# A vision-transformer layer on eight cores: inputs laid out as the on-chip tiles are, short pieces turned as whole runs, new orders

## The chip, the cores and the metric

One Trainium2 chip, all 8 of its cores. Each core computes 8 of the 64 images, with one program and no traffic between cores. The metric is the device time of the slowest core, in microseconds; the median of three runs of the kernel before is 552.05 us. How the host arranges its arrays before the launch is not part of the time.

## The reference

```
h = tok(x)                                 # 197 tokens of 192 per image
h = h + attn(layernorm(h))                 # 8 heads of 96, bias by distance
h = h + ffn(layernorm(h))                  # 12 heads of 64, gated

tok:  p = patches of 16 x 16 x 3 = 768 pixels, 196 of them
      tokens = p @ W.T + b;  class token ahead;  + pos_embed
attn: q, k, v = x @ w_q, x @ w_k, x @ w_v
      softmax(q k^T * 96^-0.5 + bias[clip(j - i)]) v @ w_o
      bias = rel_emb summed over its 96 values, by distance, clipped at 99
ffn:  q, k, v = x @ qkv_w + qkv_b;  q, k layer-normalised by head, w and b
      softmax(q k^T * 64^-0.5) v, times the head's gate
      gates: softmax(x wg0), softmax(x wg1), top 2 of softmax(x wg)
      concatenated heads @ proj_w + proj_b
```

All in 32-bit floats. Layer normalisation has no weights of its own except for the heads of the second attention.

## The kernel before

**Tiling.** An image's 197 tokens lie in two tiles of 99 and 98 rows. Behind the first attention the tokens of all images follow one another in 13 "runs" of 128 rows (the last two have 99 and 98), so the second layer's products are made by run. One image thus lies in two or three pieces of runs; `pieces(img)` gives run, first row, length and place in the image.

**Who does what.** TensorE: the embedding (`embed`, L950, 6 products of 128 pixels a tile, two instructions each), transposes of the normalised rows (L957, L958, L966), q, k and v of both layers in five products of split operands (L980, L1057), scores (L1101 first attention, L1112 second), transposes of the probabilities (L1123), the mix with the values (L1138, L1149), the output product (L1074), the projection (L991), and the transposes of the second layer's q and k (`ft`, L1067). ScalarE: exponentials, copies out of PSUM, high halves of the splits. VectorE: maxes, reciprocals, low halves, sums, normalisation. GpSimd: multiplication by the reciprocals (`scale`), powers, and zeroing at the start. SP issues every DMA.

**Order.** Nothing is scheduled at run time: five word lists, `PE_WORK`, `ACT_WORK`, `DVE_WORK`, `POOL_WORK`, `SP_WORK`, hold the order of each engine's work, item by item: `tok:0.1` is image 0, tile 1; `score:a3.2` is the score of the first attention, image 3, head 2; `f` is the second attention. Each engine walks its list, and semaphores keep the dependences. `HEAD_ORDER` is the order of the heads over all images.

**The start.** `load_tok` brings the patch weights as rows of 768 into the room of `dist`; TensorE turns them with 16 transposes (L934), ScalarE and VectorE copy them out (L1178, L1366, L1370). `load_x` (L755) has six DMAs an image: three channels, twice, the second time 8 pixels further on. A partition then holds half a pixel row of a patch, 96 partitions are used, and `x_thirds` (L1302, ScalarE) copies what is beyond column 6 of each 8 into the 32 partitions left, so that the six products have 128 pixels each. The weights of the first layer come by head, in rows of 96 values (384 bytes); `w1_high` and `w1_low` split them (L1188, L1414). `sum_distances`, `turn_rel` and `extend_distances` make one row of the bias per head; `write_distances` writes it 16 times to HBM and `read_distances` (L806) reads it back shifted, row by row, in seven DMAs. The first `maxes` (L1607) needs it. `warm_up` runs products of the identity (L925).

**SP's waits.** `load_x` of an image waits until the embedding of the one before is made; `load_h`, `load_v`, `store` wait for what they move. What stands behind a waiting item waits too.

**ft.** For each image and each pair of heads j, q and k are turned piece by piece: for a piece of n rows that starts at row `row` of its run, the instruction reads rows 0 to row + n and writes that many columns; the columns ahead of the piece are garbage that the piece before overwrites.

```
for k in (1, 0):
    for t, row, n, at in pieces(img):
        a = k * V_W + j * 128
        to = k * SEQ + at - row + FT_LEAD[img]
        ins = nc.tensor.transpose(bank[:, to:to + row + n], qk2[0:row + n, IN_RING[t], a:a + 128],
                                  ident[0:row + n, 0:row + n])
```

The pieces by image (run, first row, rows): 0: (0, 0, 128) (1, 0, 69); 1: (1, 69, 59) (2, 0, 128) (3, 0, 10); 2: (3, 10, 118) (4, 0, 79); 3: (4, 79, 49) (5, 0, 128) (6, 0, 20); 4: (6, 20, 108) (7, 0, 89); 5: (7, 89, 39) (8, 0, 128) (9, 0, 30); 6: (9, 30, 98) (10, 0, 99); 7: (11, 0, 99) (12, 0, 98).

Of the kernel before, what the change touches and what calls it, by code (L numbers as in the profile page):

```python
# [137 lines left out]
turn_p:a1.0 score:a1.5 v1:1.1 turn_p:a1.1 v1:1.2 score:a1.6 v1:1.3 x2t:0.0 turn_p:a1.2 score:a1.7 mix:a1.0
turn_p:a1.3 mix:a1.1 turn_p:a1.4 qk2:0.0 turn_p:a1.5 x1t:2.0 mix:a1.2 qk2:0.1 mix:a1.3 qk2:0.2 mix:a1.4
turn_p:a1.6 mix:a1.5 turn_p:a1.7 v2:0.0 v1:2.0 mix:a1.6 mix:a1.7 v2:0.1 qk1:2.0 out:1.0 qk1:2.1 out:2.0 v1:2.1  # L140
qk1:2.2 score:a2.0 tok:3.0 x2t:1.0 score:a2.1 tok:3.1 qk2:1.0 qk2:1.1 turn_p:a2.0 qk2:1.2 qk1:2.3 v1:2.2
score:a2.2 v2:1.0 qk1:2.4 v2:1.1 score:a2.3 x2t:2.0 v1:2.3 turn_p:a2.1 score:a2.4 qk2:2.0 score:a2.5 mix:a2.0
qk1:2.5 qk2:2.1 turn_p:a2.2 score:a2.6 mix:a2.1 turn_p:a2.3 ft:0.0 score:a2.7 tok:4.0 turn_p:a2.4 score:f0.0
turn_p:a2.5 mix:a2.2 ft:0.1 qk2:2.2 mix:a2.3 ft:0.2 v2:2.0 mix:a2.4 score:f0.2 turn_p:a2.6 mix:a2.5 turn_p:a2.7
v2:2.1 mix:a2.6 turn_p:f0.0 ft:0.3 x1t:3.0 score:f0.4 turn_p:f0.1 mix:a2.7 tok:4.1 ft:0.4 turn_p:f0.2 score:f0.6
ft:0.5 out:3.0 turn_p:f0.3 v1:3.0 qk1:3.0 qk1:3.1 mix:f0.0 mix:f0.2 score:f0.8 x2t:3.0 turn_p:f0.4 turn_p:f0.5
v1:3.1 qk2:3.0 v2:3.0 turn_p:f0.6 score:a3.0 qk2:3.1 qk1:3.2 turn_p:f0.7 v2:3.1 score:f0.10 mix:f0.4 turn_p:f0.8
qk2:3.2 v1:3.2 turn_p:f0.9 score:a3.1 qk1:3.3 turn_p:a3.0 score:a3.2 v1:3.3 qk1:3.4 turn_p:f0.10 mix:f0.6
mix:f0.8 turn_p:f0.11 qk1:3.5 score:a3.3 score:a3.4 tok:5.0 ft:1.0 score:a3.5 turn_p:a3.1 mix:a3.0 score:a3.6
mix:f0.10 turn_p:a3.2 score:a3.7 turn_p:a3.3 mix:a3.1 tok:5.1 x1t:4.0 turn_p:a3.4 mix:a3.2 mix:a3.3 score:f1.0  # L150
ft:1.1 proj:0.0 turn_p:a3.5 mix:a3.4 ft:1.2 score:f1.2 turn_p:a3.6 turn_p:a3.7 mix:a3.5 v1:4.0 mix:a3.6 mix:a3.7
ft:1.3 turn_p:f1.0 score:f1.4 turn_p:f1.1 out:4.0 ft:1.4 score:f1.6 ft:1.5 turn_p:f1.2 out:5.0 x2t:4.0
# [1658 lines left out]
```

## Time and profile before

| | |
|---|---|
| median of 3 runs (lowest, highest) | 552.05 us (551.34, 552.75) |
| the profiled execution: its time | 550.05 us |
| its span on the slowest core (core 1) | 548.3 us |
| spans of the eight cores | 544.5 to 548.3 us |
| mean granted TensorE clock of the cores | 0.981 to 0.988 |
| busy: TensorE, ScalarE, VectorE, GpSimd | 526.2, 413.0, 335.7, 239.2 us |
| moved by DMA | 31.21 MB in 31785 packets |

The profiled execution is one run; its slowest core's span is 1.75 us shorter than its time, and the time lies 2.0 us under the median. A matmul's duration in the profile includes its way through the array and overlaps the next one, so what an instruction costs in a full queue is the distance between two starts. "PEld" is the weight load of a matmul; it runs beside the matmul ahead of it. The granted clock is 1.00 at 2.4 GHz and 0.50 at 1.2 GHz.

### The profile page before, as it was taken

What the parts mean: (1) busy time and instruction counts of PE and PEld (TensorE: products, weight loads), DVE (VectorE), ACT (ScalarE), POOL (GpSimd) and SP (SyncE); (2) the same over time, 40 slices, a digit from 0 to 9 for tenths busy, and PEclk for the clock granted to TensorE, in tenths of its full rate; (3) what the DMA queues carried; (4) which work ended last, traced back from release to release, by engine and by line L of the source; (5) the groups of instructions that cost most, each with busy time, mean ns of one, the idle gap of its engine ahead of it and who ended that gap; (6) DMA issues with size and microseconds to landing.
All of it is one profiled execution on the core that took longest, in us unless ns stands there. A gap on an engine that the chain in (4) does not pass through costs nothing.

```text
span 548.3 us, 11887 instructions; the slowest of 8 cores (544.5 to 548.3 us)
## 1 busy us (share of the span) xinstructions
PE 526.2 (96%) x3777; PEld 462.6 (84%) x3777; DVE 335.7 (61%) x1183; ACT 413.0 (75%) x1338; POOL 239.2 (44%) x250
## 2 busy tenths in 40 slices
PE   5768999999999999999999999999999999999897
PEld 5767999999998888889998888898888987787676
DVE  1461548567767665656558564567657654888762
ACT  2435888766986888876787887768787898777884
POOL 5020744334455524353436542246642633756652
PEclk9768999999999999999999999999999999999999
...
DMA packets 31785, 31.21 MB, mean 57 GB/s; under 512 B 9727, under 2 KB 28185, under 8 KB 31531
## 3 DMA queue, kind: packets, MB, share of 16 engines
...
## 4 chain that ended last, share of the span: by engine, by line
PE 88%; ACT 3%; DVE 3%; SPq 3%; issue 1%; DMA 1%; POOL 0%; POOLq 0%; ACTq 0%; DVEq 0%
PE bank_q L980 17%; PE bank_t L1123 11%; PE bank_q L1057 10%; PE bank_s L1101 8%; PE bank_c L1138 7%; PE bank_s L1112 7%; PE bank_c L1149 6%; PE bank_q L1067 5%; PE bank_q L950 5%; PE bank_q L1074 5%; PE bank_q L991 4%; SPq L781 1%; DMA h<-in_L_tok_class_token 1%; ACT prob L1262 1%; SPq L755 1%
## 5 line engine op out<-in xcount | busy, mean ns | idle before, releaser
L1745 POOL TENSOR_TENSOR prob<-prob,rec 99x394 f32<-99x394 f32 x160 | 140.6, 882 | 226.1 <-DVE rec L1625 114.4
L1262 ACT ACTIVATE prob<-bank_s,negmax 99x197 f32<-99x197 f32 x192 | 79.4, 427 | 13.3 <-DVE negmax L1615 11.6
L1272 ACT ACTIVATE probt<-bank_t 99x396 f32<-99x396 f32 x160 | 77.7, 501 | 11.2 <-PE bank_t L1123 7.0
L1123 PEld LDWEIGHTS bank_t<-ident,prob 99*99 99x99 f32 x640 | 71.9, 166 | 14.1 <-issue 8.2
L1123 PE MATMUL bank_t<-ident,prob 99*99 99x99 f32 x640 | 82.3, 256 | 1.3 <-POOL prob L1745 0.7
L1615 DVE TENSOR_REDUCE negmax<-bank_s 99x2 f32<-99x394 f32 x96 | 52.5, 564 | 36.1 <-PE bank_s L1112 35.2
L1739 POOL TENSOR_TENSOR ss<-ss,eps_pow 128x12 f32<-128x12 f32 (+2 forms) x26 | 60.6, 2333 | 19.2 <-DVE ss L1527 19.0
L1607 DVE CUSTOM_DVE_ANT_0 prob<-bank_s,dist 99x197 f32<-99x197 f32 x128 | 41.1, 360 | 39.1 <-PE bank_s L1101 15.8
L1262 ACT ACTIVATE prob<-prob,negmax 99x197 f32<-99x197 f32 x128 | 57.3, 453 | 8.9 <-DVE negmax L1607 8.7
L1250 ACT ACTIVATE turned_qk<-bank_q,aff 128x197 f32<-128x197 f32 x96 | 44.3, 517 | 15.6 <-PE bank_q L1067 12.8
L1138 PE MATMUL bank_c<-probt,values 99*96 99x198 f32 (+1 forms) x256 | 51.7, 332 | 0.0
L980 PE MATMUL bank_q<-w_lo_a,xh 128*99 128x384 f32 (+7 forms) x97 | 43.0, 443 | 4.0 <-DVE xh L1477 2.3
L1234 ACT ACTIVATE qkt<-bank_q 96x396 f32<-96x396 f32 x48 | 23.8, 495 | 28.3 <-PE bank_q L1057 19.9
L1112 PE MATMUL bank_s<-turned_qk 64*99 64x198 f32 x384 | 44.0, 347 | 1.0 <-ACT turned_qk L1250 1.0
L950 PE MATMUL bank_q<-wtok,ximg 128*99 128x192 f32 (+1 forms) x192 | 37.6, 350 | 6.4 <-ACT ximg L1302 6.1
L950 PEld LDWEIGHTS bank_q<-wtok,ximg 128*99 128x99 f32 (+1 forms) x192 | 35.6, 259 | 7.7 <-issue 6.6
L1101 PE MATMUL bank_s<-qkt 96*99 96x198 f32 x192 | 40.9, 336 | 0.1
L1138 PEld LDWEIGHTS bank_c<-probt,values 99*96 99x96 f32 (+1 forms) x256 | 38.9, 163 | 2.2 <-ACT probt L1272 0.3
L1149 PE MATMUL bank_c<-probt,values 98*64 98x198 f32 (+1 forms) x384 | 39.6, 339 | 0.3 <-ACT probt L1272 0.3
L1262 ACT ACTIVATION_READ_ACCUMULATOR prob<-bank_s,negmax 99x1 f32 x192 | 39.8, 207 | 0.0
L1112 PEld LDWEIGHTS bank_s<-turned_qk 64*99 64x99 f32 x384 | 28.3, 161 | 10.2 <-issue 5.6
L1067 PE MATMUL bank_q<-ident,qk 128*128 128x128 f32 (+4 forms) x228 | 36.2, 265 | 0.3 <-DVE v2s L1511 0.3
...
## 6 DMA issues: line engine op xcount, KB each, us to landing
...
```

The costliest lines, as they stand in the source:

```text
L950: ins = nc.tensor.matmul(bank[0:KEYS[r], 0:DIM], cols, wtok[:, w, :], start=(w == 0), stop=(w == TOK_W - 1))
L980: ins = nc.tensor.matmul(bank_out, a[:, at], b[:, cols], start=(i == 0), stop=(i == len(tt) - 1))
L1067: ins = nc.tensor.transpose(bank[:, to:to + row + n], qk2[0:row + n, IN_RING[t], a:a + 128], ident[0:row + n, 0:row + n])
L1101: ins = nc.tensor.matmul(bank_s[n % BANKS_S][0:ROWS, r * COLS:(r + 1) * COLS], q[:, TILE_AT[r]], k, start=True, stop=True)
L1112: ins = nc.tensor.matmul(bank_s[(n + a) % BANKS_S][0:ROWS, r * COLS:(r + 1) * COLS], qk[rows, 0, TILE_AT[r]], qk[rows, 1, :], start=True, ...
L1123: ins = nc.tensor.transpose(bank_t[n % BANKS_T][0:ROWS, kt_ * COLS + r * ROWS:kt_ * COLS + (r + 1) * ROWS], prob[n % 4][:, r, TILE_AT[kt_] ...
L1138: ins = nc.tensor.matmul(context_of(head.unit, slice(0, AD)), v1[0:keys, kt_, head.i * AD:(head.i + 1) * AD], probt[n % PROBTS][0:keys, kt ...
L1149: ins = nc.tensor.matmul(context_of(head.unit, slice(a * FD, (a + 1) * FD)), v2[head.img % 2][0:keys, kt_, f * FD:(f + 1) * FD], probt[(n ...
L1262: ins = nc.scalar.activation(prob[n % 4][:, r, 0:SEQ], a, ACT.Exp, bias=negmax[n % 4][:, r:r + 1], scale=-1.0 if head.att else 1.0, accum_ ...
L1272: nc.scalar.activation(probt[n % PROBTS][:, :, :].rearrange("p a n -> p (a n)"), bank_t[n % BANKS_T][0:ROWS, 0:2 * COLS], ACT.Copy).then_i ...
L1739: nc.gpsimd.tensor_tensor(b, a, eps_pow[0:rows, 0:n], ALU.pow).then_inc(done, 1)
L1745: nc.gpsimd.tensor_tensor(pr, pr, rec[n % 4][:, :].unsqueeze(2).to_broadcast([ROWS, TILES, SEQ]), ALU.mult).then_inc(s_prob, 1)
```

## The change

1. The host lays every input out as the on-chip tile that receives it (`laid_out`), and each load is one DMA of long rows (for the first layer's weights two, for the table of distances three). The pixels of an image come as 128 partitions of 196 x 6 values; the patch weights come turned. The 16 transposes of the weights, their copies, `x_thirds`, the six warm-up products behind the transposes and their semaphores are gone. Class token, bias and positions come as two whole tiles. SP waits for one count of 16 where it was 96 for an image.
2. In `ft` the pieces with `row + n <= 64` (the last pieces of images 1, 3 and 5, of 10, 20 and 30 rows) are turned as whole runs of 128 rows with a rotated identity, which puts the n wanted columns last, and ahead of the other pieces, which overwrite the rest. The identity gets 30 more columns.
3. All five lists and `HEAD_ORDER` are new. TensorE's gets three items `keep_warm`, of four products of the identity each, ahead of turn_p:f6.2, f6.10 and f7.0. `POOL`'s exponent tile is one column that is broadcast; three small tiles are one.

```diff
+TURNED_AROUND = max([n for img in range(IMAGES) for _, row, n, _ in pieces(img) if not row and n <= 64])
+def turning(img):
+    return sorted(pieces(img), key=lambda piece: piece[1] or piece[2] > 64)
...
-tok:0.0 tok:0.1 warm_up2:0.0 x1t:0.0 turn_rel:0.0 v1:0.0 qk1:0.0 qk1:0.1 v1:0.1 qk1:0.2 warm_up3:0.0 score:a0.0
-v1:0.2 qk1:0.3 score:a0.1 v1:0.3 tok:1.0 qk1:0.4 score:a0.2 score:a0.3 qk1:0.5 turn_p:a0.0 score:a0.4 score:a0.5
...
+warm_up2:0.0 tok:0.0 tok:0.1 turn_rel:0.0 x1t:0.0 tok:1.0 warm_up3:0.0 v1:0.0 qk1:0.0 v1:0.1 v1:0.2 v1:0.3
+qk1:0.1 score:a0.0 qk1:0.2 qk1:0.3 score:a0.1 qk1:0.4 score:a0.2 qk1:0.5 score:a0.3 turn_p:a0.0 score:a0.4
...
-x_thirds:0.0 w1_high:0.0 w1_high:0.1 split_hi1:0.0 w1_high:0.2 qk_copy:0.0 qk_copy:0.1 qk_copy:0.2 v_copy:0.0
...
-w1_low:0.0 positions:0.0 new_h:0.0 new_h:0.1 normalise1:0.0 sum_distances:0.0 sum_distances:0.1 w1_low:0.1
-split_lo1:0.0 extend_distances:0.0 w1_low:0.2 v_copy:0.0 head_means:0.0 v_copy:0.1 maxes:a0.0 maxes:a0.1
...
+positions:0.0 new_h:0.0 sum_distances:0.0 new_h:0.1 sum_distances:0.1 extend_distances:0.0 normalise1:0.0
+w1_low:0.0 split_lo1:0.0 w1_low:0.1 w1_low:0.2 new_h:1.0 v_copy:0.0 v_copy:0.1 head_means:0.0 maxes:a0.0
...
-first_tok:0.0 load_x:0.0 first_wq:0.0 first_wv:0.0 first_pos:0.0 first_rel:0.0 first_wk:0.0 load_w2:0.0
-write_distances:0.0 load_x:1.0 read_distances:0.0 move_h:0.0 load_w2:0.1 load_wo:0.0 load_wp:0.0 move_h:1.0
...
+first_tok:0.0 load_x:0.0 first_pos:0.0 first_rel:0.0 first_wv:0.0 load_x:1.0 first_wq:0.0 first_wk:0.0
+move_h:0.0 write_distances:0.0 load_w2:0.0 read_distances:0.0 load_w2:0.1 load_x:2.0 move_h:1.0 load_wp:0.0
...
-                for g in range(2):
-                    for c in range(CHANNELS):
-                        part = slice(2 * c * PATCH + g, 2 * (c + 1) * PATCH, 2)
-                        w = SIDE - g * PW
-                        sp.dma_start(ximg[part, :, 0:w], x_rows[img, c, :, :, g * PW:SIDE]).then_inc(s_x, 16)
+                sp.dma_start(ximg[:, TOK_W:], x[img, :, :]).then_inc(s_x, 16)
...
                     for k in (1, 0):
-                        for t, row, n, at in pieces(img):
-                            a = k * V_W + j * 128
-                            to = k * SEQ + at - row + FT_LEAD[img]
-                            ins = nc.tensor.transpose(bank[:, to:to + row + n], qk2[0:row + n, IN_RING[t], a:a + 128],
-                                                      ident[0:row + n, 0:row + n])
+                        for t, row, n, at in turning(img):
+                            a, rows = k * V_W + j * 128, row + n
+                            to, turn = k * SEQ + FT_LEAD[img] + at - row, ident[0:rows, 0:rows]
+                            if row + n <= 64:
+                                rows = RUN
+                                to, turn = to + n - RUN, ident[:, n:n + RUN]
+                            ins = nc.tensor.transpose(bank[:, to:to + rows], qk2[0:rows, IN_RING[t], a:a + 128], turn)
...
+            def keep_warm(n):
+                after(pe, s_pte, n + 1 - BANKS_T)
+                for _ in range(KEEP_WARM):
+                    nc.tensor.matmul(bank_t[n % BANKS_T][:, 0:128], ident[:, 0:128], ident[:, 0:128],
+                                     start=True, stop=True)
...
-            def x_thirds(img):
-                act.wait_ge(s_x, (img + 1) * (2 * CHANNELS * 16))
...
+    pixels = a["x"].reshape(ALL_IMAGES, CHANNELS, GRID, PATCH, GRID, PATCH).transpose(0, 2, 4, 1, 3, 5)
+    pixels = pixels.reshape(ALL_IMAGES, PATCHES, TOK_W, 128).transpose(0, 3, 1, 2)
```

## Rows read from the trace of the kernel before

**Rows 1.** The page: span, busy times, granted clock in 40 slices (tenths).

```profile
span 548.3 us, 11887 instructions; the slowest of 8 cores (544.5 to 548.3 us)
...
PE 526.2 (96%) x3777; PEld 462.6 (84%) x3777; DVE 335.7 (61%) x1183; ACT 413.0 (75%) x1338; POOL 239.2 (44%) x250
...
PEclk9768999999999999999999999999999999999999
```

**Rows 2.** Windows of the start: length, busy of PE, PEld, DVE, ACT, POOL; clock, DMA, GB/s.

```profile
8.85:14.90 6.05, 0.00 (x0) 0.01 (x1) 0.72 (x3) 2.23 (x3) 0.89 (x5) 0.82 1.29 197
14.90:21.40 6.50, 6.47 (x26) 6.08 (x27) 1.82 (x2) 2.94 (x4) 0.00 (x0) 0.64 0.86 117
...
33.90:39.90 6.00, 5.95 (x25) 5.82 (x26) 2.21 (x3) 1.98 (x4) 2.90 (x2) 0.50 0.68 127
```

**Rows 3.** Timeline of the start: start, duration, engine, line, count, idle before and releaser.

```profile
12.53 2.25 ACT L1302 ACTIVATE ximg<-ximg 32x392 f32<-32x392 f32 x3 [4.89 <-DMA ximg<-in_x]
14.93 6.45 PE L950 MATMUL bank_q<-wtok,ximg 128*99 128x192 f32 x24 [6.11 <-ACT ximg L1302]
...
31.72 1.88 ACT L1188 ACTIVATE w_hi_c<-values 64x576 fp32r<-64x576 f32 x4
...
33.95 0.50 PE L1057 MATMUL bank_q<-xh,w_lo_a 128*128 128x198 f32 x1 [1.18 <-DVE w_lo_c L1414]
...
51.80 0.36 DVE L1607 CUSTOM_DVE_ANT_0 prob<-bank_s,dist 99x197 f32<-99x197 f32 x1 [4.26 <-DMA dist<-dist_ext]
```

**Rows 4.** Timeline, SP's queue: issue of the image's loads and of the distances.

```profile
32.73 6.57 SPq L755 DMA_DIRECT2D ximg<-in_x  x6
39.34 3.34 SPq L806 DMA_DIRECT2D dist<-dist_ext  x7
```

**Rows 5.** Timeline, TensorE: warm-ups at 1.57 and 21.22 us, and item qk1:0.4.

```profile
1.57 4.55 PE L925 MATMUL bank_s<-ident 128*128 128x128 f32 x20 [1.57 <-POOL ident L1720]
...
21.22 3.73 PE L925 MATMUL bank_s<-ident 128*128 128x128 f32 x32
...
54.23 0.36 PE L1057 MATMUL bank_q<-xh,w_lo_a 128*128 128x198 f32 x1 [0.38 <-ACT values L1223]
```

**Rows 6.** Chain that ended last: start, what the piece adds to the chain, line, count.

```profile
55.60 1.34 PE bank_s L1101 x8
...
79.43 2.07 PE bank_q L950 x12
...
107.53 0.89 PE bank_q L980 x5
108.42 1.19 PE bank_q L1057 x10
```

**Rows 7.** Groups of instructions: x_thirds, busy and mean ns, idle before.

```profile
L1302 ACT ACTIVATE ximg<-ximg 32x392 f32<-32x392 f32 x24 | 18.4, 767 | 5.2 <-DMA ximg<-in_x 4.9
```

**Rows 8.** Windows of 2 us, as rows 2; the last number is GB/s.

```profile
10.00:12.00 2.00, 0.00 (x0) 0.00 (x0) 0.00 (x0) 0.00 (x0) 0.00 (x0) 1.00 1.29 213
...
50.00:52.00 2.00, 1.77 (x9) 1.35 (x9) 0.20 (x1) 1.56 (x3) 0.00 (x0) 0.93 0.95 320
```

**Rows 9.** Timeline: groups of six and four of ft with what follows; a short weight load.

```profile
194.88 1.06 PE L1067 MATMUL bank_q<-ident,qk 128*128 128x128 f32 x6
195.87 0.91 PE L1101 MATMUL bank_s<-qkt 96*99 96x198 f32 x4
...
261.69 0.53 PE L1067 MATMUL bank_q<-ident,qk 128*128 128x128 f32 x4
262.05 0.85 PE L1101 MATMUL bank_s<-qkt 96*99 96x198 f32 x4
...
210.80 0.36 PEld L1067 LDWEIGHTS bank_q<-ident,qk 10*128 10x128 f32 x3 [0.17 <-issue]
```

**Rows 10.** Waits: engine, line, releaser; us in total, times, longest.

```profile
PEld bank_q L1067 <- issue: 9.2, 48, 0.3
```

**Rows 11.** A window near the end, as rows 2.

```profile
500.00:540.00 40.00, 37.71 (x307) 28.11 (x305) 27.21 (x92) 33.84 (x124) 22.60 (x22) 1.00 0.11 32
```

More of the change, by code:

```diff
@@ L138 @@
[L138 to L152, printed above, removed]
@@ new lines @@
+turn_p:a0.4 mix:a0.3 tok:2.0 tok:2.1 turn_p:a0.5 turn_p:a0.6 x1t:1.0 mix:a0.4 turn_p:a0.7 mix:a0.5 mix:a0.6
+mix:a0.7 v1:1.0 qk1:1.0 out:0.0 qk1:1.1 score:a1.0 v1:1.1 qk1:1.2 score:a1.1 qk1:1.3 turn_p:a1.0 score:a1.2
+score:a1.3 v1:1.2 score:a1.4 v1:1.3 qk1:1.4 turn_p:a1.1 qk1:1.5 turn_p:a1.2 x2t:0.0 score:a1.5 mix:a1.0 mix:a1.1
+score:a1.6 turn_p:a1.3 score:a1.7 mix:a1.2 qk2:0.0 mix:a1.3 qk2:0.1 v2:0.0 turn_p:a1.4 x1t:2.0 turn_p:a1.5
+qk2:0.2 mix:a1.4 turn_p:a1.6 mix:a1.5 turn_p:a1.7 v1:2.0 mix:a1.6 mix:a1.7 v2:0.1 qk1:2.0 out:1.0 qk1:2.1
@@ new lines @@
+out:2.0 tok:3.0 x2t:1.0 score:a2.0 qk1:2.2 qk2:1.0 score:a2.1 qk2:1.1 qk2:1.2 v1:2.1 score:a2.2 v1:2.2 v2:1.0
+qk1:2.3 turn_p:a2.0 v2:1.1 score:a2.3 tok:3.1 qk1:2.4 turn_p:a2.1 turn_p:a2.2 score:a2.4 x2t:2.0 qk1:2.5
+score:a2.5 qk2:2.0 score:a2.6 v1:2.3 score:a2.7 ft:0.0 turn_p:a2.3 mix:a2.0 mix:a2.1 ft:0.1 score:f0.0 ft:0.2
+mix:a2.2 turn_p:a2.4 mix:a2.3 qk2:2.1 v2:2.0 turn_p:a2.5 qk2:2.2 v2:2.1 score:f0.2 turn_p:a2.6 ft:0.3 mix:a2.4
+turn_p:a2.7 turn_p:f0.0 mix:a2.5 mix:a2.6 x1t:3.0 mix:a2.7 ft:0.4 score:f0.4 turn_p:f0.1 turn_p:f0.2 out:3.0
@@ new lines @@
+mix:a3.2 tok:5.0 score:f1.0 turn_p:a3.4 turn_p:a3.5 mix:a3.3 tok:5.1 turn_p:a3.6 mix:a3.4 turn_p:a3.7 mix:a3.5
+score:f1.2 x1t:4.0 mix:a3.6 turn_p:f1.0 mix:a3.7 v1:4.0 ft:1.2 turn_p:f1.1 out:4.0 ft:1.3 score:f1.4 ft:1.4
+out:5.0 ft:1.5 x2t:4.0 score:f1.6 mix:f1.0 turn_p:f1.2 qk2:4.0 qk2:4.1 v2:4.0 turn_p:f1.3 qk1:4.0 qk2:4.2
+score:f1.8 tok:6.0 tok:6.1 turn_p:f1.4 v2:4.1 turn_p:f1.5 turn_p:f1.6 v1:4.1 qk1:4.1 score:f1.10 mix:f1.2
+mix:f1.4 x2t:5.0 turn_p:f1.7 score:a4.0 turn_p:f1.8 qk1:4.2 score:a4.1 qk2:5.0 qk1:4.3 qk2:5.1 turn_p:f1.9
@@ new lines @@
+mix:a5.5 score:f3.2 x1t:6.0 turn_p:f3.0 mix:a5.6 mix:a5.7 tok:7.1 out:7.0 v1:6.0 ft:3.3 score:f3.4 turn_p:f3.1
+out:8.0 turn_p:f3.2 ft:3.4 x2t:7.0 score:f3.6 mix:f3.0 ft:3.5 qk2:7.0 turn_p:f3.3 v2:7.0 qk2:7.1 mix:f3.2
+score:f3.8 turn_p:f3.4 turn_p:f3.5 v2:7.1 qk2:7.2 turn_p:f3.6 qk1:6.0 turn_p:f3.7 x2t:8.0 score:f3.10 mix:f3.4
+mix:f3.6 turn_p:f3.8 qk1:6.1 qk2:8.0 turn_p:f3.9 score:a6.0 qk1:6.2 v1:6.1 score:a6.1 turn_p:f3.10 qk1:6.3
+score:a6.2 qk1:6.4 turn_p:f3.11 qk2:8.1 score:a6.3 v2:8.0 mix:f3.8 mix:f3.10 turn_p:a6.0 score:a6.4 qk1:6.5
@@ L1165, in _ @@
                     project_first()
+                elif what == "keep_warm":
+                    keep_warm(a)
                 elif what == "turn_rel":
@@ L1339, in _ @@
                     gate_exps(a)
-                elif what == "x_thirds":
-                    x_thirds(a)
                 elif what == "w1_high":
```

567 lines of the change are left out of this document (266 added, 301 removed).

## The prediction

> **What bounds the kernel now.** I read the page first: TensorE is busy 526.2 us of a 548.3 us span, and its chain ends the run [rows 1]. So time can only come out of TensorE's queue: idle stretches in it, instructions that do no useful work, work at the lower clock, and gaps between instructions. The page's slices put the low clock into the first four slices of 13.7 us [rows 1]. The windows of the start say what they are [rows 2]: nothing runs from 8.85 to 14.90 us, the first embedding (24 instructions, 6.45 us) runs at a granted clock of 0.64, and at 33.90 to 39.90 us the clock is at 0.50, the level of 1.2 GHz, after a stretch in which TensorE mostly waited.
>
> The timeline names the waits [rows 3]. The embedding starts at 14.93 us, behind three ScalarE copies (12.53 us, 2.25 us) that themselves waited for the pixels. Image 0's first q/k product starts at 33.95 us, behind the last part of w1_low. VectorE's first maxes start only at 51.80 us, after 4.26 us of waiting for the distances to land. The SP rows say why: the first distance read is issued at 39.34 us, behind six image loads whose issue held the queue for 6.57 us from 32.73 us [rows 4].
>
> **A mark to compare by.** The item qk1:0.4 starts at 54.23 us [rows 5]. Ahead of it lie, in both orders, exactly the same items: three embedding tiles, x1t:0, turn_rel, four v1, four qk1 and two scores. By pieces of the chain at full clock they cost: a tile 2.07 us (12 instructions), a v1 0.89 us (5), a qk1 1.19 us (10), two scores 1.34 us (8) [rows 6]; x1t and turn_rel have six instructions of the kind that takes 0.1 us, 0.6 us. The sum is 6.2 + 3.6 + 4.8 + 1.3 + 0.6 = 16.5 us. So 38 us of the first 54 are loss.
>
> **Part 1, inputs laid out in HBM.** It takes away 16 transposes of the patch weights with 6 warm-ups, 48 image loads for 8 (each pixel came twice: 1155 KB an image, now 588 KB), and x_thirds, 24 ScalarE copies of 18.4 us in all [rows 7]. The new start, by rows:
> - Rate. Long rows (the 1152 KB of the second layer's weights and what follows) moved at 320 GB/s in the window 50 to 52 us; the 864 and 896 byte pixel rows and the first 384 byte weight rows at 213 GB/s in an earlier one [rows 8]. The new rows have 3 to 4.7 KB. Bounds: 200 and 320; I take 290, near the long rows.
> - Patch weights and image 0, 1.19 MB issued first, have landed by about 2 + 4.1 + 1 = 7 us. TensorE is then still in its warm-ups: 20 instructions of 4.55 us from 1.57 us, and 32 more take 3.7 us [rows 5]. So the embedding runs from about 9.5 to 13.6 us at full clock.
> - Load of image 1, w_q and w_k: SP waits with image 1 for that embedding and puts the other two behind it: 1.78 MB from 14.1 us, landed at 14.1 + 6.1 + 2 = 22 us. w1_high of w_k ends 3 us later (its four copies of the lower rows took 1.88 us, the two of the upper ones about half [rows 3]), its last w1_low 1 us after that, 2.5 us of issue and landing on top: qk1:0.0 at 28.5 us instead of 33.95. The wait that SP adds has everything behind it: both weights, move_h and the distances.
> - TensorE's own chain (new_h, sum_distances, turn_rel, normalise1, x1t, the tile tok:1.0, warm-up, v1:0.0) ends near 26 us and is covered; with its tile and warm-up at 1.2 GHz it ends near 28, and only just is.
> - Distances: the table is ready near 17 us, written once SP is through with w_k (21 us), and read behind 579 KB of weights: landed near 32 us. By then TensorE has v1, qk1 and two scores left to do, so it is covered.
> - From 28.5 us to the mark: qk1, three v1, three qk1, two scores, 1.2 + 2.7 + 3.6 + 1.3 = 8.8 us, and 0.9 us for bank waits: 38.2 us instead of 54.23. **Gain 16 us.** Bounds: 11 (200 GB/s and every wait in series) and 19 (320 GB/s, no bank waits).
>
> The Trainium skill (DMA: Bandwidth & Descriptors, Specifications) puts line rate at 512 bytes a descriptor and above. By that the pixel rows were at it already; at their measured 213 GB/s the start would gain 13 us. The trace disagrees [rows 8].
>
> x_thirds also frees ScalarE in the steady part, 16.1 us over seven images. Its busy share is 75% and TensorE's 96% [rows 1], so I put that at nothing; if the freed time loosens the stretches where TensorE waits for probt, it is up to 2 us.
>
> **Part 2, short pieces turned as whole runs.** Images 1, 3 and 5 end with a piece of 10, 20 or 30 rows, turned 12 times each, 36 in all. A group of four full pieces takes 0.36 us from its start to the next instruction's; a group of six with two short ones 0.99 us, and each weight load of a short one stands 0.17 us behind the load before it [rows 9]. Six full ones would take 6 x 0.09 = 0.55 us. That is 0.44 us a group, less (about 0.35) where a neighbour is a 64-row or 64-column instruction of the second attention, which has such a gap of its own. TensorE's weight loads of L1067 show the same as 9.2 us of idle time in 48 places [rows 10]. 18 groups x 0.40 = **7.2 us**, bounds 4 and 9. Sorting the pieces costs nothing; the 30 added identity columns are made by GpSimd before its first work, under 0.5 us, covered by its long wait.
>
> The Trainium skill (TensorEngine Tiling, Key Properties) says that a change of tiling mode drains TensorE, which agrees with the 0.17 us ahead of each short load. The same skill (TensorE: Matmul & The Clock Gate, Why this matters for your kernels) gives a matmul of K=32 the time of K=128, so nothing is lost by widening.
>
> **Part 3, the orders.** The work is the same but for three keep_warm of 4 matmuls, 24 instructions x 0.117 = 2.8 us [rows 5]. They stand in the stretch where TensorE was idle 2.3 us of 40 [rows 11], so 2 us remain. Counted from both lists, changes between full and 64-wide instructions go from 144 to 149 without the short pieces: at most 5 x 0.17 = 0.85 us by the gap of rows 9, I take 0.4. The order of everything else I can't price; bounds 5 us either way (visible idle plus a few waits an image), and I take nothing.
>
> **Sum.** The profiled execution: 550.05 us (span 548.3 and 1.75 around it). 550.05 - 16 - 7.2 + 2 + 0.4 = 529.25. It was 2.0 us below the median of the runs, 552.05, so **531.3 us**.
>
> **Rivals.**
> - The start stays bound by its loads (0.15). Eight cores load at once, and SP's new wait ahead of image 1 puts both weights and the distances late. For it: the DMA engines were full while TensorE waited at 8.85 to 14.90 us, at 197 GB/s [rows 2]. Against: bytes fall and rows lengthen. With 200 GB/s, and distances at 38 us: gain 9 instead of 16, 538.3 us.
> - Short pieces give nothing (0.05): the drain is due to neighbours and 36 wider transposes cost 36 x 0.03 = 1 us. Against: the gap stands ahead of each short load. 531.3 + 7.2 + 1 = 539.5 us.
> - The orders give more than the parts (0.10): with ScalarE's 18 us free, waits and short gaps between instructions close by 7 us: 524.3 us.
> - Slower (0.04): in the last 50 us TensorE waits for VectorE and ScalarE often enough to fall to 1.2 GHz, as it did after the waits before 33.90 us; three keep_warm hint at it. Price: the work there, about 42 us, doubles once; if half of it or more runs low (21 us on top), the gain is used up: 531.3 + 30 = 561 us. Against: TensorE was idle 6% of the time there, at clock 1.00 [rows 11].
> - That the change doesn't do what it says: had the compiler kept many short descriptors for the new loads, it is the first rival.
>
> **Numbers.** Forecast 0.66; the rivals as given. The range goes to the two middle rivals and adds the bounds of parts 1 and 2: 523 to 543. A measurement of this kernel tells 0.3% (1.7 us) from no change. Faster by more: 0.66 + 0.15 + 0.05 + 0.10 = 0.96, less 0.01 for orders that lose more than expected: 0.95; same 0.01; slower 0.04.
>
> **What would show it.** Right: the embedding starts at 9 to 10 us; first q/k product at 27 to 30 us; the maxes don't wait for distances; qk1:0.4 at 36 to 41 us; L1067 has no short forms, its idle weight loads fall below 4 us, and groups of six take 0.55 to 0.6 us outside 64-wide neighbours; TensorE busy near 507 us. Wrong: a clock under 1.00 behind the mark, loads at 200 GB/s in the first 20 us, or more than 12 us of TensorE idle behind the mark.

## The result, and the profile after

The kernel after takes 531.49 us (median of 4 runs), the kernel before on the same chip 551.92 us (4 runs). The ratio is 0.9625, 95% interval 0.9606 to 0.9644: 20.7 us less. One run of after (612.33 us) was disturbed on part of the chip; all ratios, and the medians of the experiments below, leave such runs out, and without it the median of after is 531.25 us. The profiled execution took 531.25 us as well.

The page: TensorE is still what bounds the kernel. Its busy time fell by 11.3 us beside [rows 1], the span by 18.9 us.

```profile
span 529.4 us, 11788 instructions; the slowest of 8 cores (525.3 to 529.4 us)
...
PE 514.9 (97%) x3773; PEld 458.2 (87%) x3773; DVE 336.6 (64%) x1179; ACT 392.7 (74%) x1312; POOL 238.5 (45%) x249
...
PEclk9789999999999999999999999999999999999999
```

The start, timeline of after on its slowest core (core 5), rows of TensorE, ScalarE and VectorE:

```profile
10.24 4.37 PE L909 MATMUL bank_q<-wtok,ximg 128*99 128x192 f32 x24
...
17.77 0.38 PE L900 MATMUL bank_s<-ident,h1b 128*8 128x128 f32 x1 [3.17 <-DVE h1b L1328]
...
21.04 3.79 PE L909 MATMUL bank_q<-wtok,ximg 128*99 128x192 f32 x12
...
30.36 0.37 PE L1013 MATMUL bank_q<-xh,w_lo_a 128*128 128x198 f32 x1 [2.42 <-DVE h L1577]
...
40.30 0.39 PE L1013 MATMUL bank_q<-xh,w_lo_a 128*128 128x198 f32 x1
...
24.18 0.94 ACT L1151 ACTIVATE w_hi_a<-qk 128x576 fp32r<-128x576 f32 x2 [2.39 <-DMA values<-in_w_q]
...
29.95 0.36 DVE L1577 TENSOR_TENSOR h<-bank_q,posb 99x192 f32<-99x192 f32 x1
...
40.63 0.36 DVE L1546 CUSTOM_DVE_ANT_0 prob<-bank_s,dist 99x197 f32<-99x197 f32 x1 [3.16 <-PE bank_s L1059]
```

The first maxes on core 0, whose mark comes first of the eight (35.02 us):

```profile
37.07 0.36 DVE L1546 CUSTOM_DVE_ANT_0 prob<-bank_s,dist 99x197 f32<-99x197 f32 x1 [4.86 <-DMA dist<-dist_ext]
```

Beside [rows 3, 5]: the embedding starts at 10.24 us instead of 14.93 and runs at full clock; the first q/k product starts at 30.36 us instead of 33.95; the mark, qk1:0.4, is at 40.30 us instead of 54.23. So 13.9 us of the gain lie ahead of the mark. The first maxes start at 40.63 us. That row names TensorE's score as the releaser, but the score had been done for some three microseconds; on the seven other cores the row names the distances (waits of 1.8 to 4.9 us), so they are what came last. On core 5 TensorE had other work meanwhile. On the cores that are ahead of it the cover was not complete: TensorE waited 1.35 us behind the mark on core 0, 1.2 us on core 4 and 0.5 us on core 7, which costs nothing as long as core 5 is the slowest.

SP's queue in the start of after. The reading of the distances stands at 29.95 us though what is ahead of it was issued by 21.8 us, because it waits for the write to HBM to land:

```profile
14.63 0.35 SPq L740 DMA_DIRECT2D ximg<-in_x  x1
15.02 0.43 SPq L761 DMA_DIRECT2D qk<-in_w_q  x1
...
16.62 0.65 SPq L761 DMA_DIRECT2D values<-in_w_k  x1
...
19.40 0.81 SPq L774 DMA_DIRECT2D dist_ext<-probt  x1
...
29.95 3.08 SPq L782 DMA_DIRECT2D dist<-dist_ext  x7
```

The lower rows of w_k, issued at 16.62 us (KB, us from issue to landing); they had landed by 26.9 us:

```profile
values<-in_w_k SPq DMA_DIRECT2D x1, 192.0 KB, 10.3
```

Windows of after (length; busy of TensorE, its weight loads, VectorE, ScalarE, GpSimd with counts; granted clock, DMA share, GB/s):

```profile
4.00:6.00 2.00, 2.00 (x11) 2.00 (x10) 0.00 (x0) 0.00 (x0) 1.94 (x2) 1.00 1.05 180
...
8.00:10.00 2.00, 2.00 (x20) 2.00 (x19) 0.00 (x0) 0.00 (x0) 1.33 (x6) 1.00 0.97 265
...
14.60:26.90 12.30, 7.04 (x40) 6.36 (x39) 8.82 (x24) 5.62 (x10) 0.72 (x1) 0.72 0.83 207
...
18.00:24.00 6.00, 3.91 (x16) 3.40 (x15) 4.17 (x12) 0.86 (x2) 0.00 (x0) 0.50 0.99 250
...
40.00:42.00 2.00, 2.00 (x17) 1.99 (x16) 1.22 (x8) 1.29 (x4) 0.00 (x0) 1.00 0.85 357
```

The packets of the windows 8 to 10 us and 40 to 42 us, by size:

```profile
DMA packets 276, 0.53 MB, mean 265 GB/s; under 512 B 31, under 2 KB 183, under 8 KB 276
DMA packets 89, 0.71 MB, mean 357 GB/s; under 512 B 12, under 2 KB 12, under 8 KB 12
```

With the DMA engines nearly or wholly busy the first inputs came at 180 to 265 GB/s, none of their packets over 8 KB, and image 1, w_q and w_k in a stretch of 207 GB/s. The 357 GB/s at 40 to 42 us are rows of over 8 KB, the second layer's weights, and so are most of the bytes behind the 320 GB/s of [rows 8]: they are no measure for rows of 3 to 4.7 KB. The clock fell from 1.00 to 0.50 in the stretch from 14.6 to 20.4 us, in which TensorE did little but wait, and was 0.50 in the window 18 to 24 us.

The same kernel, cut at the mark:

```profile
0.00:40.29 40.29, 31.04 (x182) 29.20 (x183) 15.71 (x37) 13.56 (x25) 10.11 (x25) 0.87 0.78 172
40.30:529.40 489.10, 483.88 (x3593) 428.96 (x3591) 320.94 (x1142) 379.15 (x1287) 228.43 (x224) 1.00 0.13 40
```

Before, the same cut gave 494.07 us behind the mark (548.3 - 54.23). So 5.0 us of the gain lie there. The cut is steady from core to core: 493.9 to 494.1 us on the eight cores of before, 489.0 to 490.5 on those of after. The next rows, a group of six of ft with what follows and the waits of ft's weight loads, show where the gain is: this group takes 0.65 us, one of before 0.99 [rows 9], and the idle time of ft's weight loads is 3.5 us in 10 places instead of 9.2 in 48 [rows 10]. All 18 groups of six together take 12.2 us from their starts to the next instruction's, in before 18.5.

```profile
184.23 0.82 PE L1026 MATMUL bank_q<-ident,qk 128*128 128x128 f32 x6
184.88 1.34 PE L1103 MATMUL bank_c<-probt,values 99*96 99x198 f32 x7
...
PEld bank_q L1026 <- issue: 3.5, 10, 1.1
```

The spans of the other cores of after are 525.3 to 529.1 us, and they follow the start: core 0 has its first q/k product at 26.18 us, its mark at 35.02 us and a span of 525.5 us, core 5 has 30.36, 40.30 and 529.4 us. The metric takes the core that gets through the start last.

### The profile page after: what moved, and what is told of

Read it like the earlier page. It is cut to its first block, busy times and chain, and to the rows that moved or that the text cites. A ratio compares the mean times of both kernels' runs of the same rounds, so it can differ in the third digit from the quotient of the medians.

```text
span 529.4 us, 11788 instructions; the slowest of 8 cores (525.3 to 529.4 us)
## 1 busy us (share of the span) xinstructions
PE 514.9 (97%) x3773; PEld 458.2 (87%) x3773; DVE 336.6 (64%) x1179; ACT 392.7 (74%) x1312; POOL 238.5 (45%) x249
## 4 chain that ended last, share of the span: by engine, by line
PE 93%; DMA 2%; DVE 2%; issue 1%; ACT 1%; POOL 1%; SPq 0%; DVEq 0%; POOLq 0%; ACTq 0%
PE bank_q L939 18%; PE bank_t L1081 11%; PE bank_q L1013 10%; PE bank_c L1103 8%; PE bank_s L1059 8%; PE bank_s L1070 7%; PE bank_c L1114 6%; PE bank_q L909 6%; PE bank_q L1032 5%; PE bank_q L950 5%; PE bank_q L1026 4%; DMA values<-in_w_k 2%; PE bank_s L893 2%; PE bank_t L1090 1%; PE bank_q L925 1%
## 5 line engine op out<-in xcount | busy, mean ns | idle before, releaser
L1687 POOL TENSOR_TENSOR prob<-prob,by_row 99x394 f32<-99x394 f32 x160 | 142.0, 891 | 201.3 <-DVE by_row L1568 109.2
L1225 ACT ACTIVATE prob<-bank_s,by_row 99x197 f32<-99x197 f32 x192 | 79.6, 430 | 17.8 <-DVE by_row L1554 13.9
L1081 PEld LDWEIGHTS bank_t<-ident,prob 99*99 99x99 f32 x640 | 72.5, 166 | 13.8 <-issue 10.5
L1554 DVE TENSOR_REDUCE by_row<-bank_s 99x2 f32<-99x394 f32 x96 | 51.9, 563 | 23.9 <-PE bank_s L1070 23.2
L1681 POOL TENSOR_TENSOR ss<-ss,eps_pow 128x12 f32<-128x12 f32 (+2 forms) x26 | 59.0, 2269 | 15.4 <-DVE ss L1466 15.3
L1225 ACT ACTIVATE prob<-prob,by_row 99x197 f32<-99x197 f32 x128 | 57.4, 454 | 5.8 <-DVE by_row L1546 5.3
L939 PE MATMUL bank_q<-w_lo_a,xh 128*99 128x384 f32 (+8 forms) x97 | 41.7, 430 | 0.0
L1225 ACT ACTIVATION_READ_ACCUMULATOR prob<-bank_s,by_row 99x1 f32 x192 | 40.3, 210 | 0.0
L1439 DVE COPY qk<-bank_q 128x512 f32<-128x512 f32 (+2 forms) x39 | 26.9, 689 | 18.9 <-PE bank_q L939 18.6
L1070 PEld LDWEIGHTS bank_s<-turned_qk 64*99 64x99 f32 x384 | 28.3, 161 | 10.7 <-issue 6.3
```

Source lines behind the costliest of these rows:

```text
L939: ins = nc.tensor.matmul(bank_out, a[:, at], b[:, cols], start=(i == 0), stop=(i == len(tt) - 1))
L1070: ins = nc.tensor.matmul(bank_s[(n + a) % BANKS_S][0:ROWS, r * COLS:(r + 1) * COLS], qk[rows, 0, TILE_AT[r]], qk[rows, 1, :], start=True, ...
L1081: ins = nc.tensor.transpose(bank_t[n % BANKS_T][0:ROWS, kt_ * COLS + r * ROWS:kt_ * COLS + (r + 1) * ROWS], prob[n % 4][:, r, TILE_AT[kt_] ...
L1225: ins = nc.scalar.activation(prob[n % 4][:, r, 0:SEQ], a, ACT.Exp, bias=negmax[n % 4][:, r:r + 1], scale=-1.0 if head.att else 1.0, accum_ ...
L1681: nc.gpsimd.tensor_tensor(b, a, eps_pow[0:rows, :].to_broadcast([rows, n]), ALU.pow).then_inc(done, 1)
L1687: nc.gpsimd.tensor_tensor(pr, pr, rec[n % 4][:, :].unsqueeze(2).to_broadcast([ROWS, TILES, SEQ]), ALU.mult).then_inc(s_prob, 1)
```

## The experiments

Every ratio below is to the kernel before, run beside it on the same chip; after stands at 0.9625. A difference of 0.01 in the ratio is 5.5 us.

**e1, the old orders.** After, with the six lists of before (less the x_thirds items, which have no work any more).

The lists' first words, TensorE's and SP's:

```diff
-warm_up2:0.0 tok:0.0 tok:0.1 turn_rel:0.0 x1t:0.0 tok:1.0 warm_up3:0.0 v1:0.0 qk1:0.0 v1:0.1 v1:0.2 v1:0.3
+tok:0.0 tok:0.1 warm_up2:0.0 x1t:0.0 turn_rel:0.0 v1:0.0 qk1:0.0 qk1:0.1 v1:0.1 qk1:0.2 warm_up3:0.0 score:a0.0
...
-first_tok:0.0 load_x:0.0 first_pos:0.0 first_rel:0.0 first_wv:0.0 load_x:1.0 first_wq:0.0 first_wk:0.0
+first_tok:0.0 load_x:0.0 first_wq:0.0 first_wv:0.0 first_pos:0.0 first_rel:0.0 first_wk:0.0 load_w2:0.0
```

> The changed kernel (ratio 0.9625 to the kernel before) with all six lists of the kernel before, x_thirds taken out of ScalarE's. Theory of the prediction: the loads and the whole-run transposes carry the gain, and the orders only cost the keep_warm. Then this stays within 3 us of the changed kernel: ratio 0.958 to 0.968. With the old order image 1 is loaded behind w_k, so w_q and w_k don't wait for the embedding, but the distances wait behind image 1's single load. Rival: the orders carry a good part, as the old ones were fitted to other loads: a ratio of 0.972 or more, with TensorE waiting over 5 us longer behind qk1:0.4.

Measured: 539.19 us, 0.9787 (0.9762 to 0.9811), so 8.9 us slower than after by the ratios. The rival's ratio held, but not its place: behind the mark TensorE is idle for 6.2 us, against 5.2 in after. Rows of e1's slowest core (core 3): SP, TensorE's first q/k product and mark, the stretch behind it, and a window near the end.

```profile
27.79 0.56 SPq L737 DMA_DIRECT2D ximg<-in_x  x1
33.02 3.10 SPq L779 DMA_DIRECT2D dist<-dist_ext  x7
...
28.93 0.50 PE L1010 MATMUL bank_q<-xh,w_lo_a 128*128 128x198 f32 x1 [1.08 <-DVE w_lo_c L1350]
...
48.82 0.36 PE L1010 MATMUL bank_q<-xh,w_lo_a 128*128 128x198 f32 x1 [0.23 <-ACT values L1183]
...
48.82:539.50 490.68, 484.47 (x3567) 429.33 (x3567) 317.61 (x1135) 377.40 (x1283) 227.37 (x223) 0.99 0.12 36
...
500.00:510.00 10.00, 8.82 (x66) 6.71 (x66) 7.52 (x34) 8.49 (x32) 4.34 (x4) 0.76 0.21 70
```

The mark is 8.5 us later than in after. So under the old orders the layout moved it from 54.23 to 48.82 us, and the new order of the start, on top of the layout, did the rest: 5.4 and 8.5 us. By the median of the eight cores (51.6, 47.4, 37.5 us) it is 4.2 and 9.9. The new order under the old layout was not run, so what either is worth alone is not shown. The first q/k product starts at 28.93 us, no later than in after; what the new order shortens is the way from there to the mark, 19.9 us in e1 and 9.9 in after (20.3 in before). With the old order image 1's pixels are asked for at 27.79 us, not at 14.63, and the tile tok:1.0 and 20 warm-up products, 2.4 us for either, stand behind the first q/k product (at 46.19 and 35.78 us); in after they stand ahead of it (21.04 and 24.67 us), where TensorE would else wait for w_k. Ahead of the mark TensorE has 182 instructions in both; here they are busy 34.67 us of 48.81 us, in after 31.04 of 40.29: 4.9 us of the 8.5 are idle time, 3.6 are the same work at a lower clock.

**e2, short pieces as before.** After, with ft's old loop.

```diff
-                        for t, row, n, at in turning(img):
+                        for t, row, n, at in pieces(img):
...
-                            if row + n <= 64:
-                                rows = RUN
-                                to, turn = to + n - RUN, ident[:, n:n + RUN]
```

> The changed kernel with the short pieces turned as before, 36 instructions of 10 to 30 rows, in the order of the runs. Theory: each such instruction is put apart from its neighbours by about 0.17 us at either end, 0.40 us a group of q and k, 18 groups: 7.2 us slower than the changed kernel, ratio near 0.9755, range 0.970 to 0.979. Rival: the gaps belong to neighbouring 64-wide instructions, or are covered by other waits: less than 2 us slower, ratio below 0.967.

Measured: 537.82 us, 0.9766 (0.9746 to 0.9787): 7.8 us slower than after. A group of six and the waits of ft's weight loads, in e2:

```profile
183.73 1.07 PE L1023 MATMUL bank_q<-ident,qk 128*128 128x128 f32 x6
...
PEld bank_q L1023 <- issue: 9.5, 46, 1.1
```

The pattern of [rows 9, 10] is back, 18.5 us for the 18 groups of six: the 36 short pieces cost 7 to 8 us also in the new orders.

**e3, no keep_warm.** The three items taken out of TensorE's list.

```diff
-keep_warm:f6.2
...
-keep_warm:f6.10
...
-keep_warm:f7.0
```

> The changed kernel without the three keep_warm items (24 instructions of the identity). Theory: TensorE would else wait about as long there, so 1 to 2 us are saved at most: ratio 0.9590 to 0.9625, granted clock 1.00 to the end. Rival: without them the clock falls to 0.50 in the last 50 us, and the time goes up by more than 3 us: ratio above 0.968, with clock under 1.00 in the windows behind 470 us.

Measured: 529.64 us, 0.9622 (0.9604 to 0.964): no difference from after that a ratio can tell (the intervals are 1 us wide to either side). The granted clock was 1.00 from 470 to 520 us on all eight cores of its profile, so this run gives no sign that the items are needed. The stretch behind the mark of its slowest core (core 5):

```profile
40.53:528.70 488.17, 481.91 (x3569) 426.35 (x3567) 320.93 (x1142) 379.91 (x1287) 228.41 (x224) 1.00 0.13 40
```

It is 0.9 us shorter than in after. There keep_warm has TensorE busy for 3.4 us, so for most of them it would else have waited.

**e4, whole-run transposes alone.** Before, with part 2 (and the small tiles of part 3 that make room for the wider identity).

```diff
+TURNED_AROUND = max([n for img in range(IMAGES) for _, row, n, _ in pieces(img) if not row and n <= 64])
...
-                        for t, row, n, at in pieces(img):
+                        for t, row, n, at in turning(img):
...
+                            if row + n <= 64:
+                                rows = RUN
+                                to, turn = to + n - RUN, ident[:, n:n + RUN]
```

> The kernel before with the whole-run transposes alone, and the two small tiles made smaller that give it room. Theory: 7 us faster than the kernel before, ratio 0.984 to 0.992, the same number as undoing it in the changed kernel gives. Rival: in the old order other engines' waits take the place, and the ratio is above 0.995.

Measured: 543.42 us, 0.9876 (0.9857 to 0.9896): 6.8 us faster than before. The stretch behind the mark (54.66 us there), in e4:

```profile
54.66:541.60 486.94, 481.05 (x3567) 426.80 (x3567) 317.12 (x1135) 390.62 (x1301) 227.25 (x223) 1.00 0.17 45
```

486.9 us against 494.07 of before is 7.1 us: the term, read where it acts. It is also 2.2 us less than behind the mark of after, of which keep_warm is 0.9 (e3). Behind the mark the new orders bring nothing.

**e5, weights first; e6, and their high halves first.** After, with w_q and w_k issued ahead of image 1, which waits in SP's queue; e6 also moves a part of ScalarE's list.

```diff
-first_wv:0.0 load_x:1.0 first_wq:0.0 first_wk:0.0 move_h:0.0
+first_wv:0.0 first_wq:0.0 first_wk:0.0 load_x:1.0 move_h:0.0
```

In e6 also:

```diff
-w1_high:0.0 split_hi1:0.0 w1_high:0.1 w1_high:0.2
+w1_high:0.0 w1_high:0.1 split_hi1:0.0 w1_high:0.2
```

> The kernel after, with SP's queue alone changed at the start: the loads of w_q and w_k are issued ahead of the load of image 1, which waits for a token buffer (in the profile of after it is issued at 14.6 us and the two weights behind it at 15.0 and 16.0 us). Theory (what is left of the start is the arrival of w_q and w_k, behind a wait in SP's queue): they land 3 to 5 us earlier, the first q/k product starts near 28 us instead of 30.4 on the slowest core, the mark (the fifth q/k product of image 0) near 38 instead of 40.3, and the whole is 1.5 to 2.5 us faster than after, ratio 0.958 to 0.960 beside 0.9625. Rival (the start is bound by what the DMA engines deliver, 180 to 265 GB/s in the first 14 us, whatever the order): w_v and the tokens come later by what the two come earlier, the mark stays within 0.7 us of 40.3, ratio 0.961 to 0.964.

> As e5_weights_first, and in ScalarE's list the high part of w_q stands ahead of the split of image 0's normalised tokens. Theory: with the weight landed before the tokens are normalised, its high part is ready when the tokens are, and another 0.5 to 1 us goes from the start: ratio 0.956 to 0.959. Rival (the weight lands after the tokens are normalised, so ScalarE stands and the tokens' split comes late): v's first product starts later by 1 to 3 us, and the whole is as e5 or up to 2 us slower than it.

Measured: e5 530.08 us, 0.9625 (0.9603 to 0.9647); e6 531.87 us, 0.9645 (0.9624 to 0.9667). Neither is faster than after, and e6 fits its rival (as e5 or up to 2 us slower). Rows of e5's slowest core (core 7), TensorE:

```profile
24.77 4.14 PE L901 MATMUL bank_q<-wtok,ximg 128*99 128x192 f32 x12 [4.64 <-DMA ximg<-in_x]
...
40.71 0.39 PE L1005 MATMUL bank_q<-xh,w_lo_a 128*128 128x198 f32 x1
```

The rival of e5 held: image 1's pixels, issued at 13.58 us behind 1.2 MB of weights, now come last and TensorE waits 4.64 us for them; the mark is at 40.71 us. So of these three loads the one asked for last is what TensorE waits for, whichever it is.

**e7 and e12, work given back to ScalarE.** Eight copies of 128 columns ahead of split_hi1 of images 1 to 7, meant as the 16 us that x_thirds had there; the profile has them at 11.9 us in all, 1.7 us a block: in e7 with the lists of after, in e12 with those of e1.

```diff
                 if img > 0:
+                    for n in range(8):
+                        nc.scalar.activation(pad[:, n * 128:(n + 1) * 128], ident[0:32, 0:128], ACT.Copy)
```

> The kernel after, with ScalarE given back the work that the removed third part of the tokens was: eight extra copies of 128 columns (about 2.3 us) ahead of the split of the tokens of images 1 to 7, some 16 us of ScalarE in all; nobody reads what they write. Theory (the prediction's: ScalarE is not what the steady state waits for, so the 16 us taken from it are worth nothing or little): 0 to 2 us slower than after, ratio 0.9625 to 0.966. Rival (the new orders are packed so that ScalarE's relief is used, since its exponentials and copies feed TensorE within a few us): 4 us or more slower, ratio 0.970 or more.

> The kernel of e1_old_orders with the eight copies of e7_act_pad on ScalarE ahead of the split of images 1 to 7 (16 us of ScalarE in all). Theory (under the lists of before ScalarE has room, since those were made with a third part of the tokens' work in them; only the new lists use what was freed): 0 to 2 us slower than e1, ratio 0.978 to 0.983. Rival (a block of copies in that place holds TensorE up whatever the lists, so that e7's loss of 6 us says nothing of the new ones): 4 us or more slower than e1, ratio 0.986 or more.

Measured: e7 537.46 us, 0.9738 (0.9716 to 0.9761), 6.2 us slower than after. That spoke against the prediction, but e12 takes the reading away: 546.07 us, 0.9912 (0.9886 to 0.9937), 6.9 us slower than e1. The block costs the same under both sets of lists. A stretch of e7 with the longest wait of TensorE between 60 and 480 us (us in total, times, longest), and a stretch of e12:

```profile
120.00:180.00 60.00, 58.68 (x430) 52.36 (x430) 41.99 (x143) 47.54 (x159) 29.65 (x29) 1.00 0.16 50
...
PE bank_q L1033 <- ACT ctx L1259: 1.6, 2, 1.3
```

```profile
180.00:480.00 300.00, 297.54 (x2226) 263.23 (x2226) 192.33 (x706) 243.99 (x850) 136.26 (x136) 1.00 0.11 35
```

TensorE, which in after was busy 60.00 us of that first stretch, now idles in it. Between 60 and 480 us it waits 3.9 us for ScalarE's copies (ctx and probt) and 1.5 us for xh, where in after it waits 0.5 us in all: 1.7 us in one piece stops an engine whose copies TensorE needs soon. So e7 does not say what removing x_thirds is worth. e4 and e1 come nearer: the same order behind the mark, with x_thirds and without. 486.9 us with; without, 490.7, of which some 3.4 us are the low clock at 500 to 520 us (0.76 and 0.90 of the full clock over 10 us each), so 487.3. Cores 0 and 6 of e1, whose clock stayed at 1.00, have 487.9 and 487.4 us; the eight of e4 486.8 to 487.6. The freed time was worth nothing that shows.

**e8, short weight rows.** After, with w_q, w_k and w_v left by head in HBM, rows of 384 bytes.

```diff
-                    sp.dma_start(dst[0:b - a, STAGED_AT[k]], w[a:b, :]).then_inc(s_stage1[n], 16)
+                    sp.dma_start(dst[0:b - a, STAGED_AT[k]].rearrange("e (h d) -> e h d", h=AH),
+                                 w[:, a:b, :].rearrange("h e d -> e h d")).then_inc(s_stage1[n], 16)
```

> The kernel after, with w_q, w_k and w_v left in HBM by head, as in before, so that their rows are 384 bytes instead of 3 KB; all other inputs as in after. Theory (the start is bound by how fast the first weights arrive, and short rows are what made them slow): their loads take longer by 1 to 3 us each, the first q/k product starts 1 to 2.5 us later and the whole is 1 to 2.5 us slower, ratio 0.964 to 0.967. Rival (rows of 384 bytes load as fast as long ones once the scattered position and token rows are gone): within 0.5 us of after. Second rival (the short rows were most of what the start lost): 4 us or more, ratio 0.970 or more.

Measured: 534.99 us, 0.9705 (0.9682 to 0.9727), 4.4 us slower than after: the second rival's size, but not its reason. Rows of its slowest core (core 3), SP (with the landing of w_k's lower rows), VectorE and TensorE:

```profile
16.17 4.30 SPq L761 DMA_DIRECT2D values<-in_w_k  x1
...
values<-in_w_k SPq DMA_DIRECT2D x1, 192.0 KB, 10.0
...
29.18 3.08 SPq L783 DMA_DIRECT2D dist<-dist_ext  x7
...
42.99 0.36 DVE L1547 CUSTOM_DVE_ANT_0 prob<-bank_s,dist 99x197 f32<-99x197 f32 x1 [5.50 <-DMA dist<-dist_ext]
...
29.52 0.37 PE L1014 MATMUL bank_q<-xh,w_lo_a 128*128 128x198 f32 x1 [1.27 <-DVE h L1578]
...
43.70 1.64 PE L1060 MATMUL bank_s<-qkt 96*99 96x198 f32 x4 [3.93 <-DVE by_row L1547]
```

The first q/k product is not late at all. The distances are: they came 2.4 us after those of after, while the mark of this core (38.37 us) is 1.9 us ahead, and that used up the cover. TensorE waited 3.93 us and then ran at a clock of 0.83 in the window 40 to 60 us, a loss of some 3.4 us; behind the mark this core takes 496.1 us instead of 489.1. Here the wait that the change had taken out of the path is back in it. Issuing the lower rows of w_k held SP for 4.30 us, against 0.65 us in after; but the reading of the distances was issued no later (29.18 us, 29.95 in after). It took longer to land: 13.8 us against 10.7. Why is not shown.

The Trainium skill (DMA: Bandwidth & Descriptors, Specifications) puts line rate at 512 bytes and above. The whole of e8 agrees in sign; its weights do not show it: the lower rows of w_k landed 10.0 us after their issue in rows of 384 bytes, and 10.3 us after it in the long rows of after; on cores 1, 6 and 7 it is 7.8 to 9.8 us in e8 and 7.9 to 10.2 in after.

**e11, the distances early.** e8, with the writing and the reading of the distances ahead of image 0's residual store (move_h:0).

```diff
-move_h:0.0 write_distances:0.0 load_w2:0.0 read_distances:0.0
+write_distances:0.0 read_distances:0.0 move_h:0.0 load_w2:0.0
```

> The kernel of e8_short_weight_rows (w_q, w_k and w_v in rows of 384 bytes), with the distances' write to HBM and their reading back both moved ahead of image 0's residual store in SyncE's list. Theory (what e8 lost was the wait for the distances, which landed at 43.0 us and held TensorE for 3.9 us, with a lower clock behind it): the maxes of the first head start at 40.5 us or earlier, TensorE doesn't wait for them, ratio 0.961 to 0.966. Rival (it lost by the slow weights themselves): the ratio stays at 0.969 or more.

Measured: 541.04 us, 0.9814 (0.9795 to 0.9833), 6.0 us slower than e8. The ratio is on the rival's side, but neither text expected a loss. Rows of its slowest core (core 1), SP, VectorE and TensorE:

```profile
28.82 3.12 SPq L775 DMA_DIRECT2D dist<-dist_ext  x7
31.98 0.79 SPq L810 DMA_DIRECT2D h_flow<-h  x2
...
38.89 0.36 DVE L1570 TENSOR_TENSOR h<-bank_q,posb 99x192 f32<-99x192 f32 x1 [8.23 <-DMA h_flow<-h]
...
39.30 0.53 PE L1006 MATMUL bank_q<-xh,w_lo_a 128*128 128x198 f32 x1 [11.72 <-DVE h L1570]
```

The reading waits in SP's queue for the write to land, 6.2 us. Now the store of image 0's h stood behind that wait and was issued at 31.98 us. VectorE's new_h:1.0 overwrites h with image 1's and so waits for the store to land; it is also what empties the bank that the first q/k product needs. So TensorE stood still for 11.72 us. The experiment says nothing of e8's cause, which stays read from e8's rows and not tried; it shows a chain that the prediction had missed: move_h:0, new_h:1.0, bank, qk1:0.0.

**e9 and e10, the orders cut in two.** e9 has the new lists for the first stretch and the old ones behind it, without keep_warm; e10 the reverse. The first stretch is a set of items that both lists begin with: 84 of TensorE's 644, 77 of ScalarE's, 71 of VectorE's, 28 of GpSimd's and 26 of SP's. The end of it in SP's list, in e9 (what follows it is before's):

```diff
-load_h:0.0 load_x:2.0 move_bias:0.0 move_h:2.0 load_h:1.0 load_biases:0.0 load_h:2.0 load_x:3.0 move_v:0.0
-load_h:3.0
+load_h:0.0 load_wo:0.0 move_h:2.0 load_h:1.0 load_x:3.0 move_bias:0.0 load_h:2.0 load_biases:0.0 move_v:0.0
+load_h:3.0
```

> The layout and the whole-run transposes of after; of the orders only the first stretch is the new one (the first 84 of TensorE's 644 items, up to the last turning of image 1's probabilities; 77 of ScalarE's, 71 of VectorE's, 28 of GpSimd's and 26 of SyncE's), the rest of each list is that of before, without keep_warm. Theory (what the new orders carry, 8.9 us by e1_old_orders, lies in the start: the mark, the fifth q/k product of image 0, was at 40.3 us in after and at 48.8 in e1): ratio 0.960 to 0.966, within 2 us of after. Rival (they carry it all along): 3 us or more slower than after, ratio 0.968 or more.

> The complement of e9_new_start_old_rest: the first stretch in the order of before, all behind it in the new order, with keep_warm. Theory (as there): the mark is near 48.8 us again and the time is that of e1_old_orders, ratio 0.976 to 0.982. Rival: within 4 us of after, ratio 0.970 or less.

Measured: e9 528.84 us, 0.9596 (0.9569 to 0.9623); e10 541.22 us, 0.9813 (0.9793 to 0.9832). The marks of the two profiled cores (core 3 of e9, core 0 of e10), and a window of e9:

```profile
37.79 0.40 PE L792 MATMUL bank_q<-xh,w_lo_a 128*128 128x198 f32 x1
...
490.00:500.00 10.00, 8.82 (x70) 6.76 (x71) 6.70 (x35) 8.17 (x31) 3.33 (x4) 0.83 0.15 51
```

```profile
48.51 0.36 PE L792 MATMUL bank_q<-xh,w_lo_a 128*128 128x198 f32 x1 [0.23 <-ACT values L965]
```

All that the new orders carry lies in the start. e9's 1.6 us under after is within the two intervals; it is at least as fast as after. Behind the mark the new order is the slower one: 489.8 to 490.1 us on the eight cores of e10, 487.9 and 487.4 on the two cores of e1 whose clock stayed at 1.00, 2 us and more, of which keep_warm accounts for about 1 (e3). e9's window shows the clock at 0.83 on cores 3 and 4, the two with the longest spans, and at 1.00 on the other six.

## Why the prediction was right, and where it was not

The forecast was 531.3 us, the result 531.49. That it is so near is luck. The sum behind it gave 529.25 us for a profiled execution, and that took 531.25, 2.0 us more. I had added the 2.0 us by which before's profiled execution lay under its median; after's lay 0.24 us under. The two misses cancelled. What was to shrink did: the start, and the gaps of 18 groups of ft.

- **Part 1, the start: mis-sized, 13.9 us for 16.** The term that failed is the landing of w_k: 26.9 us instead of 22. The rate of 290 GB/s was taken near the 320 of [rows 8], which was measured on rows of over 8 KB; 207 GB/s was measured from 14.6 to 26.9 us, and not all of it was the three loads that the sum counts: the store of h, the distances and 579 KB of the second layer's weights had been issued behind them by 21.8 us. What each of the two made of the 4.9 us is not shown. So w_k's last part was split at 29.9 us, and the first q/k product came at 30.36, not 28.5. From there to the mark 9.7 us were predicted and 9.9 measured, with the clock at 0.72 in the window 30 to 36 us. That part 1 was written as if the layout brought it was wrong: by e1, e9 and e10 the layout brings 5.4 us of the mark, the new order of the start 8.5 on top.
- **The distances: late as well, 40.6 us for 32.** The sum of their way left out that the read waits, in SP's queue, for the write to land: from 19.40 to 29.95 us; the read then took another 10.7 us. The sign "the maxes don't wait for distances" failed: they waited on every core. The step's conclusion, that TensorE is covered, held on the slowest core of after; on e8's slowest core it did not, and that cost some 7 us behind its mark (3.9 of waiting, 3.4 of lower clock).
- **The first rival's conditions held, its price did not.** About 200 GB/s and distances at 38 us or later were to cost 7 us; they cost 2.1, since TensorE had work until the distances came. "Loads at 200 GB/s in the first 20 us" had been named as a sign of being wrong.
- **Part 2: right.** 7.2 predicted; 7.8 by e2, 6.8 by e4, 7.1 behind the mark of e4. The group's own step was off: not 0.55 us but 0.63 to 0.75, so 6.2 us for the 18 groups; the rest, 0.6 to 1.6 us, was not traced.
- **x_thirds off ScalarE: nothing, as predicted,** by e1 against e4, on cores whose clock stayed at 1.00 and, for the slowest, with the low clock taken out by estimate.
- **Part 3: mis-sized.** keep_warm 0.9 us behind the mark instead of 2, and 0.2 by the ratio (e3). The order of everything else behind the mark: predicted 0; it costs 1 to 1.5 us (after against e4, and e10 against e1, less keep_warm), within the bounds of 5. The two together are the 2.2 us by which after is longer behind the mark than e4, near the 2 + 0.4 of the sum: against the 5.0 us measured behind the mark, 7.2 - 2 - 0.4 = 4.8 was predicted. Whether more changes to 64-wide instructions, the 0.4, are part of it was not tried.
- **TensorE busy near 507 us: wrong,** 514.9. The number did not follow from the sum: behind the mark it fell from 488.2 to 483.9 us, about the parts' 4.8, ahead of it from 38.0 to 31.0.
- **A fall of the clock near the end:** not in the profile of after. It was there on single cores of e1 (0.76 and 0.90 over 10 us each), of e2 (0.83 and 0.66, with keep_warm in place) and of e9 (0.83), where the clock rows put the loss at 1.7 to 5.1 us (missing share of the clock times the window), not the 30 of that rival.
